# Eight-core FFT-mixing and expert-convolution block: gates formed during the next image, first product by thirds over eight PSUM banks, folded second normalisation

## The chip, the cores and the metric

The kernel runs on the 8 cores of one Trainium2 chip, each with its own program data and no exchange between them. The metric is the device time of the slowest core in microseconds; of several runs the median. A core has TensorE (PE in the profile, its weight loads PEld), VectorE (DVE), ScalarE (ACT), GpSimd (POOL), and SyncE (SP), on which this kernel issues every DMA. Each engine takes its instructions in order; semaphores tie them together.

## The reference, cut to what matters

```python
def _L0_conv_ref(x, ...):                       # 16 images of 32 x 32 pixels, 384 channels
    h = einsum('bhwc,cm->bhwm', x, w_pw1)       # 384 -> 768
    h = star_scale * maximum(h, 0.0) ** 2 + star_bias
    f = rfft2(h, axes=(1, 2), norm='ortho')     # 8 blocks of 96 channels
    o1 = relu(complex block product of f with w1, + b1)
    o2 = softshrink(complex block product of o1 with w2, + b2)
    y = irfft2(o2) + h
    return einsum('bhwm,mc->bhwc', y, w_pw2)    # 768 -> 384

def _L1_conv_ref(x, ...):
    xc = conv1x1(x, conv1_w) + conv1_b          # 384 -> 16
    pooled = mean(xc, axis=(2, 3))
    s = pooled @ H_w.T + H_b                    # 4 scores for each image
    g = softmax over the two largest of s, 0 elsewhere
    experts = [resize(conv3x3(resize(xc, 2**i), convl_w) + convl_b) for i in range(4)]
    out = sum(experts[e] * reshape(g, (E, B))[e])   # a plain reshape of (B, E): gates of other images too
    return conv1x1(out, conv2_w) + conv2_b      # 16 -> 384

x = x + _L0_conv_ref(_gn(x), ...)               # _gn: group norm, 32 groups, no weights
x = x + _L1_conv_ref(_gn(x), ...)
```

## The kernel before

A core runs six images, one after the other (`iteration(b)` on every engine, `NI` = 6). Images 0 to 3 (`NGATE` = 4) only give the scores from which this core's gates come; images 4 and 5 are its own, and their results go out. The order on every engine is written out by hand, and so is every semaphore wait; the program is unrolled.

Products are exact to fp32 by halves: a value is split into an upper and a lower half (fp32r), and a product is hi·hi + hi·lo + lo·hi, three matmuls of 384 columns.

One image passes through these stages. **Front**: VectorE takes statistics (`bn_front`), TensorE averages them over groups (`group_mean`, one product for the mean, one for the variance), GpSimd takes the root (`rstd`), VectorE normalises a third of the channels at a time (`normed`), ScalarE makes the upper half (`normed_hi`), VectorE the lower (`normed_lo`). **First product** `pw1(b, n)`: 16 steps of 9 matmuls, n = 8 m + t for tile t of 128 pixels and half m of the 768 channels, into two banks in turn (`front_bank`); ScalarE's `relu` empties each, GpSimd squares it (`square`), VectorE adds and subtracts neighbouring tiles (`fold_rows`). **Transforms** `transform(b, tile, parity)`: 12 groups of four products (eight passes), six of them beside the second half of the first product (`groups_beside`), six in the units; each needs all sums of its half (`hid_ready`) and the fold before it (`fold_sb`), since all use the same two banks. ScalarE copies one bank (`fold_copy`), VectorE folds (`fold`, `fold_even`), GpSimd takes the odd halves (`fold_odd`). **Units** u = 0 to 8: two block layers (`layer1_x`, `layer1_y`, one unit later `layer2_x`, `layer2_y`), ScalarE's `hidden`, GpSimd's `hidden_lo`, VectorE's `shrunk` and `real_columns`; ScalarE and GpSimd split the result (`mixed_hi`, `mixed_lo`). **Closing product** `pw2`: eight columns' groups `i`, in two halves of 9 matmuls each (`pw2_half`); VectorE empties them (`pw2_out`). In images 0 to 4 the group means of the next image's front stand between its groups. The inverse transform of an image runs in the next iteration: `columns` ahead of the first product, a round trip through memory, `inverse_rows` beside the second half of the first product, VectorE's `residual`, and the statistics `bn_x1` of the second normalisation.

Around the change, before:

- Start: GpSimd takes the first image's root and then splits all three thirds of `w_pw1`. TensorE takes the steps of the first product tile by tile, each over all three thirds of the channels. The stencil weights' products stand behind step 2, their reduction (`setup` on VectorE) behind the first pair of sums. The six transforms beside the product start at step 8. ScalarE's `signed_weights` (five instructions) stand behind step 13.
- In image 0, GpSimd splits two of the six parts of `w_pw2` in each of the units 5, 6 and 7, ScalarE one in each of units 1 to 6.
- Gates: in image 4 TensorE forms the pooled means and the scores in units 7 and 8; VectorE's order, mask, softmax and columns stand behind its last `shrunk`, ahead of the statistics of image 5's front; `pw2(4)` spreads the gates and waits for them.
- Image 5 (first own image finished): VectorE normalises x by thirds in unit 7 (`normed_x1`), TensorE's `conv1(0, ...)` stands in unit 8 between the x and y parts of layer 2, ScalarE and VectorE shift its result into the taps (`shifted`, `unshifted`), and `pw2(5)` waits for all eight taps ahead of its third group.
- Tail: inverse transform of image 5, its statistics, `normed_x1` again, `conv1(1, ...)`, the stencils of both images, `conv2` and twelve outputs.

## Time and profile before

| | us |
|---|---|
| median of 3 runs (854.17 to 857.48) | 856.49 |
| the profiled execution | 857.5 |
| its span on the slowest core, core 5 | 855.3 |
| spans of the eight cores | 845.5 to 855.3 |
| PE busy | 779.6 (91%) |
| DVE busy | 583.2 (68%) |
| POOL busy | 389.5 (46%) |
| ACT busy | 308.6 (36%) |

All times in rows are of core 5 and count from its first instruction. A row of a timeline gives start, duration, engine, line and operation, the tile written and those read, the shape of one instruction, how many follow each other, and in brackets how long the engine had been idle and what released it. The spans of matmuls are modelled at their ends and overlap; their starts are what counts. Line numbers are those of the kernel before.

### The profile page before, as it was taken

The page shows a single profiled execution, that of the slowest core. Times are in us where ns is not written, and L with a number is a line of the kernel's source. Part 1 is how long each engine was busy: PE and PEld are TensorE (multiplying, and loading weights), DVE is VectorE, ACT ScalarE, POOL GpSimd, SP SyncE. Part 2 cuts the span into 40 slices and gives each one's busy share as a digit, 9 for nine tenths or more (in the row PEclk, how much of TensorE's full clock was granted, in tenths as well). Part 3 has the DMA queues.
Part 4 walks back from the last instruction along what each step waited for, and adds up shares of the span by engine and source line. Part 5 has one row for each costly group of instructions (what it writes and reads, how often), then busy time and mean ns, then how long its engine had stood idle before and what let it go on. Part 6 is the DMA issues. An engine that isn't in the chain of part 4 may idle for free.

```text
span 855.3 us, 13299 instructions; the slowest of 8 cores (845.5 to 855.3 us)
## 1 busy us (share of the span) xinstructions
PE 779.6 (91%) x4834; PEld 662.3 (77%) x4834; DVE 583.2 (68%) x1419; ACT 308.6 (36%) x629; POOL 389.5 (46%) x554
## 2 busy tenths in 40 slices
PE   0899989999999999999999999999996999987986
PEld 0787659998769997779897779997776997765963
DVE  5676875457887367969277877388877377873474
ACT  2345441324452325443325443334431425442112
POOL 3347556146555246563346463455461346563000
PEclk9998998999999999999999999999997999988988
DMA  8402100410300601200602102402100700300003
GB/s 239 93 12 83 34 2 20 174 54 15 97 18 21 221 8 35 84 21 12 220 14 87 35 21 78 145 14 94 28 21 1 221 14 14 105 15 10 8 1 147
DMA packets 31668, 54.15 MB, mean 63 GB/s; under 512 B 9812, under 2 KB 21268, under 8 KB 31476
## 3 DMA queue, kind: packets, MB, share of 16 engines
q1 hardware_dynamic: 31604, 53.31, 21.1%
q8 instruction: 39, 0.64, 0.3%
q14 instruction: 25, 0.20, 0.1%
HBM read 32.25 MB, written 11.01 MB: 51 GB/s over the span
## 4 chain that ended last, share of the span: by engine, by line
PE 73%; DVE 15%; POOL 5%; ACT 3%; issue 2%; DMA 1%; SPq 0%; DVEq 0%; ACTq 0%; POOLq 0%
PE bank L597 7%; PE bank L681 6%; PE bank L617 6%; PE bank L682 6%; PE bank L683 6%; PE bank L586 5%; PE bank L588 5%; PE bank L587 5%; PE bank L627 4%; PE bank L660 4%; PE bank L765 3%; PE bank L725 3%; PE bank L647 3%; DVE stat L1150 2%; POOL mix_lo L1524 2%
## 5 line engine op out<-in xcount | busy, mean ns | idle before, releaser
L1502 POOL TENSOR_TENSOR hid<-hid 128x384 f32<-128x384 f32 x96 | 86.8, 904 | 194.5 <-ACT hid L918 194.5
L1517 POOL TENSOR_TENSOR mid_lo<-mid,mid_hi 128x288 fp32r<-128x288 f32 (+1 forms) x144 | 113.5, 793 | 130.7 <-ACT mid_hi L950 128.1
L681 PE MATMUL bank<-w_pw_hi,mix_hi 128*128 128x384 f32 x288 | 104.3, 362 | 19.0 <-POOL mix_lo L1524 10.5
L586 PE MATMUL bank<-w_pw_hi,xn_hi 128*128 128x384 f32 x288 | 102.9, 357 | 9.3 <-DVE xn_lo L1197 9.3
L1524 POOL TENSOR_TENSOR mix_lo<-mix_soft,mix_hi 128x512 fp32r<-128x512 f32 x72 | 90.0, 1289 | 42.0 <-ACT mix_hi L961 42.0
L682 PE MATMUL bank<-w_pw_lo,mix_hi 128*128 128x384 f32 x288 | 100.3, 348 | 0.0
L683 PE MATMUL bank<-w_pw_hi,mix_lo 128*128 128x384 f32 x288 | 100.3, 348 | 0.0
L617 PE MATMUL bank<-spec,w 96*128 96x288 f32 (+1 forms) x384 | 100.1, 404 | 0.0
L587 PE MATMUL bank<-w_pw_lo,xn_hi 128*128 128x384 f32 x288 | 97.6, 339 | 0.0
L588 PE MATMUL bank<-w_pw_hi,xn_lo 128*128 128x384 f32 x288 | 97.5, 339 | 0.0
L597 PE MATMUL bank<-tab,hid 128*128 128x136 f32 x576 | 83.6, 289 | 15.0 <-DVE hid L1075 8.1
L597 PEld LDWEIGHTS bank<-tab,hid 128*128 128x128 f32 x576 | 75.1, 193 | 28.3 <-issue 15.9
L918 ACT ACTIVATE hid<-bank 128x384 f32<-128x384 f32 x96 | 47.0, 491 | 132.8 <-PE bank L588 132.8
L1073 DVE TENSOR_TENSOR hid<-hid 128x384 f32<-128x384 f32 x48 | 28.1, 586 | 93.4 <-POOL hid L1502 93.4
L617 PEld LDWEIGHTS bank<-spec,w 96*128 96x128 f32 x384 | 70.6, 193 | 16.0 <-issue 4.2
L681 PEld LDWEIGHTS bank<-w_pw_hi,mix_hi 128*128 128x128 f32 x288 | 56.9, 197 | 25.8 <-issue 8.7
L948 ACT ACTIVATE mid<-bank,bias1x 128x288 f32<-128x288 f32 (+1 forms) x96 | 46.8, 487 | 81.9 <-PE bank L617 81.9
L1112 DVE SCALAR_TENSOR_TENSOR mix_soft<-bank,below_at,mix_soft 96x288 f32<-96x288 f32 (+1 forms) x144 | 71.6, 497 | 5.1
L1108 DVE SCALAR_TENSOR_TENSOR mix_soft<-bank,bias,spec 96x288 f32<-96x288 f32 (+1 forms) x144 | 70.4, 489 | 3.5 <-PE bank L660 3.4
L950 ACT ACTIVATE mid_hi<-mid 128x288 fp32r<-128x288 f32 (+1 forms) x144 | 62.0, 431 | 4.6
L586 PEld LDWEIGHTS bank<-w_pw_hi,xn_hi 128*128 128x128 f32 x288 | 55.0, 191 | 11.0 <-DVE xn_lo L1197 10.3
L647 PE MATMUL bank<-mid_hi,w2x_hi 128*96 128x288 f32 (+1 forms) x192 | 59.8, 311 | 3.5 <-POOL mid_lo L1517 2.5
(185 smaller groups left out, 1579.3 us busy)
## 6 DMA issues: line engine op xcount, KB each, us to landing
xin<-in_x SPq DMA_DIRECT2D x33, 512.0 KB, 5.5
by_row<-mix SPq DMA_DIRECT2D x40, 192.0 KB, 2.7
spec<-by_row SPq DMA_DIRECT2D x40, 192.0 KB, 3.8
spec<-spec SPq DMA_DIRECT2D x36, 136.0 KB, 2.3
mix_soft<-spec SPq DMA_DIRECT2D x36, 72.0 KB, 2.0
mix_soft<-spec SPq DMA_DIRECT2D x36, 64.0 KB, 2.0
x_last<-in_x SPq DMA_DIRECT2D x3, 512.0 KB, 6.6
out<-xin SPq DMA_DIRECT2D x6, 256.0 KB, 2.3
```

Source lines behind the costliest of these rows:

```text
L586: mm(o, hi, w_pw1_hi[:, k, cols], start=(k == 0), stop=False)
L587: mm(o, hi, w_pw1_lo[:, k, cols], start=False, stop=False)
L588: i = mm(o, xn_lo[:, k, t], w_pw1_hi[:, k, cols], start=False, stop=(k == KC - 1))
L597: i = mm(col_bank[t // 2][:, t % 2 * 2 * NFOLD:(t % 2 + 1) * 2 * NFOLD], hid_m[m][:, 2 * t + 1 - parity, j * P:(j + 1) * P], fold_table_sb ...
L617: t = mm(o, w1_of[r][:, kb, 0:P], spec[:, slot(kb), r, lo:hi], start=(r == 0), stop=(r == 1))
L647: mm(o, w2x_hi[:, kb, cols], upper, start=True, stop=False)
L681: mm(o, hi, w_pw2_hi[:, k, :], start=(k == 0), stop=False)
L682: mm(o, hi, w_pw2_lo[:, k, :], start=False, stop=False)
L683: t = mm(o, lo, w_pw2_hi[:, k, :], start=False, stop=(k == 2 * HT - 1))
L1502: g.tensor_tensor(r, r, r, ALU.mult).then_inc(square_sb, 1)
L1517: g.tensor_tensor(mid_lo[at_], mid[at_], mid_hi[u // 4][at_], ALU.subtract).then_inc(mid_lo_sb, 1)
L1524: g.tensor_tensor(kept_of(mix_lo[tile], half), kept_of(mix_soft[tile], half), kept_of(mix_hi[:, tile], half), ALU.subtract).then_inc(mix_s ...
```

## The change

- First image: `pw1_by_thirds` takes the first 8 steps third by third, all eight tiles of a third behind one another, each tile into its own of the eight banks. GpSimd splits only the first third of `w_pw1`, ahead of the root; VectorE splits the others between its normalising steps. The star parameters are loaded ahead of x's last third, and their product stands behind the group means. The stencil weights' products move behind step 8, their reduction on VectorE behind the first half's sums, ahead of the first fold. Its six transforms stand beside steps 10 to 15 in place of 8 to 13.
- Image 0: ScalarE's upper halves of `w_pw2` go to units 1 to 3, two in each; GpSimd's lower halves to units 2 to 6.
- Later images: `inverse_rows` stands ahead of the transform of its step; the last `fold_rows` ahead of the second `bn_x1`.
- `pw2`: the second halves of three groups are taken part by part (k outside, i inside), then those of four; the second group mean stands behind 18 matmuls in place of 27, and VectorE's `variance` ahead of its first outputs.
- Gates: pooled means at the start of image 5, scores behind its step 0, VectorE's steps between its sums, the spread in unit 7.
- Second normalisation of the own images: the weights of `conv1` are scaled by the root, its bias takes the mean's product (`mean_through`, `own_bias`), and x goes in as it is. In image 5 `conv1` moves behind the last unit, and the group that waits for the taps becomes the fifth of five.
- Tail: the last stencils are cut in parts, `conv2` goes by halves of the pixels over six banks.

```diff
+        stencil_bank, conv2_bank = bank[4:6], bank[6:8] + bank[0:4]
...
-        def groups_beside(n):
+        def groups_beside(b, n):
+            g = n - NT - (0 if b else 2)
+            return [divmod(g, 2)] if 0 <= g < 2 * HT else []
...
+            def pw1_by_thirds():
+                for k in range(KC):
+                    pe.wait_ge(xn_ready, k + 1)
+                    if k == 0:
+                        pe.wait_ge(w_pw1_sb, 1)
+                    else:
+                        pe.wait_ge(w_pw1_rest_sb, k)
+                    for t in range(NT):
+                        if (k, t) == (0, 5):
+                            pe.wait_ge(setup_dve, 2)
+                        o, hi = bank[t][:, 0:HM], xn_hi[:, k, t * P:(t + 1) * P]
+                        mm(o, hi, w_pw1_hi[:, k, 0:HM], start=(k == 0), stop=False)
+                        mm(o, hi, w_pw1_lo[:, k, 0:HM], start=False, stop=False)
+                        i = mm(o, xn_lo[:, k, t], w_pw1_hi[:, k, 0:HM], start=False, stop=(k == KC - 1))
+                        if k == KC - 1:
+                            i.then_inc(pw1_ps, 1)
...
             def pw2(b):
-                for j in range(2, len(FIRST_ORDER)):
+                for j in (2, 3, 4, 5, 6) if b < NI - 1 else (3, 4, 5, 6, 2):
                     pw2_first(b, j)
...
-                if b == NGATE:
-                    spread_gates()
-                    pe.wait_ge(gates_read, 1)
-                for j, i in enumerate(OUT_ORDER[:-1]):
-                    pw2_half(b, i, 1)
-                    if b < NI - 1 and j == 0:
+                for k in range(HT, 2 * HT):
+                    for i in OUT_ORDER[0:3]:
+                        pw2_part(b, i, k)
+                    if b < NI - 1 and k == HT:
                         group_mean(b + 1, mv[:, :, 0], mv1, gm1_ps, small_bank)
-                    if b < NI - 1 and j == 2:
+                    if b < NI - 1 and k == HT + 1:
                         group_mean(b + 1, around, chain1, gv1_ps, small_bank)
+                for k in range(HT, 2 * HT):
+                    for i in OUT_ORDER[3:7]:
+                        pw2_part(b, i, k)
...
+            def mean_through(j, to):
+                pe.wait_ge(scaled, j + 1)
+                for k in range(KC):
+                    i = mm(to[0:SK, 8:9], c1w_of[j][:, k, :], group_avg, start=(k == 0), stop=(k == KC - 1))
+                i.then_inc(mean_ps, 1)
...
-                for n in range(NT):
+                if not tail:
+                    pw1_by_thirds()
+                if b == NGATE + 1:
+                    pool_images()
+                for n in range(NT) if tail else ():
                     pw1(b, n)
-                    if not tail and n == 2:
...
-                        stencil_weights(range(E))
+                    if b == NGATE + 1 and n == 0:
+                        gate_scores()
                 for n in range(NT, 2 * NT):
                     pw1(b, n)
                     if (b, n) == (0, NT):
-                        pe.wait_ge(setup_dve, 4)
-                    for group in groups_beside(n):
-                        transform(b, *group)
+                        pe.wait_ge(stencils_in, 16 * 2)
+                        pe.wait_ge(relu_sb, 7)
+                        stencil_weights(range(E))
+                        pe.wait_ge(setup_dve, 3)
                     if tail and n - NT < 2 * KC:
                         inverse_rows(b - 1, n - NT)
+                    for group in groups_beside(b, n):
+                        transform(b, *group)
...
-                    if own >= 0 and last:
-                        conv1(own, 0)
-                        pe.wait_ge(soft_sb, 4 * UNITS * b + 4 * (UNITS - 1))
-                        conv1(own, 1)
+                    if b == NGATE + 1 and u == 7:
+                        pe.wait_ge(var2, b)
+                        spread_gates()
...
+                if own >= 0:
+                    conv1(own, 0)
+                    pe.wait_ge(soft_sb, 4 * UNITS * b + 4 * (UNITS - 1))
+                    conv1(own, 1)
                 pw2(b)
... (ScalarE)
-                    if not tail and 1 <= u <= 2 * HT:
-                        w_pw2_upper(u - 1)
+                    for k in range(2 * (u - 1), 2 * u) if not tail and 1 <= u <= HT else ():
+                        w_pw2_upper(k)
+                act.wait_ge(l2_ps, 4 * UNITS * (b + 1))
                 if own >= 0:
                     shifted(own, 0)
+                mixed_hi(b, UNITS - 2)
+                if own >= 0:
                     shifted(own, 1)
... (VectorE)
+            def scaled_conv1(j):
+                dve.wait_ge(rstd2, NGATE + j + 1)
+                v.tensor_scalar(c1w_of[j][:, :, :], c1w_sb[:, :, :], group_rstd, None, ALU.mult).then_inc(scaled, 1)
...
+                if b == NGATE + 1:
+                    pooled_out()
+                    gate_order()
+                    gate_mask()
                 for n in range(1, NT - 1, 2):
                     fold_rows(b, n)
-                    if not tail and n == 1:
-                        setup()
+                    if b == NGATE + 1 and n == 3:
+                        gate_softmax()
+                        gate_columns()
                 fold_rows(b, NT - 1)
                 for n in range(NT, 2 * NT):
+                    if (b, n) == (0, NT):
+                        stencils_out()
...
+                            fold_rows(b, 2 * NT - 1)
                             bn_x1(b - 1, 1)
-                            fold_rows(b, 2 * NT - 1)
...
+            star_out()
             normed(0, 0)
+            w_pw1_rest(1)
+            normed_lo(0, 0)
             normed(0, 1)
-            normed_lo(0, 0)
+            w_pw1_rest(2)
+            normed_lo(0, 1)
             normed(0, 2)
-            normed_lo(0, 1)
             normed_lo(0, 2)
+            scaled_tables()
... (GpSimd)
-                    if not tail and u >= 5:
-                        for k in range(2 * (u - 5), 2 * (u - 4)):
-                            w_pw2_rest(k)
+                    for k in {2: (0,), 3: (1,), 4: (2,), 5: (3, 4), 6: (5,)}.get(u, ()) if not tail else ():
+                        w_pw2_rest(k)
...
+            g.tensor_tensor(w_pw1_lo[:, 0, :], w_pw1_in[:, 0, :], w_pw1_hi[:, 0, :], ALU.subtract).then_inc(w_pw1_sb, 1)
             rstd(0, var1, rstd1)
-            for k in range(KC):
-                pool.wait_ge(split_hi, k + 1)
-                g.tensor_tensor(w_pw1_lo[:, k, :], w_pw1_in[:, k, :], w_pw1_hi[:, k, :], ALU.subtract).then_inc(w_pw1_sb, 1)
```

## Rows read from the trace of the kernel before

**Rows 1.** Waits of PE: engine, line waited for; us in total, times, longest.

```profile
PE bank L681 <- POOL mix_lo L1524: 10.5, 16, 2.4
...
PE bank L681 <- ACT xn_place L982: 5.0, 1, 5.0
PE bank L791 <- DVE gate_tmp L1256: 4.7, 1, 4.7
```

**Rows 2.** Stretches: length, busy us (count) of each engine, PEclk, DMA share, GB/s.

```profile
128.40:135.20 6.80, 6.44 (x21) 5.83 (x21) 0.66 (x2) 0.00 (x0) 5.39 (x5) 0.50 0.14 33
304.00:428.00 124.00, 119.84 (x780) 104.15 (x779) 89.04 (x222) 47.88 (x99) 62.34 (x91) 1.00 0.22 65
643.80:654.00 10.20, 5.04 (x17) 4.97 (x18) 6.85 (x20) 0.00 (x0) 1.19 (x1) 0.50 0.00 0
```

**Rows 3.** Timeline of VectorE, the first image's front.

```profile
13.54 0.17 DVE L1173 TENSOR_TENSOR gst<-gst 128x3 f32<-128x3 f32 x1
...
15.48 3.95 DVE L1190 TENSOR_SCALAR mid<-xin,gst 128x512 f32<-128x512 f32 x2 [0.74 <-POOL gst L1533]
...
21.77 1.21 DVE L1197 TENSOR_TENSOR xn_lo<-mid,xn_hi 128x1024 fp32r<-128x1024 f32 x1
23.02 1.00 DVE L1190 TENSOR_SCALAR mid<-xin,gst 128x512 f32<-128x512 f32 x2
```

**Rows 4.** Timeline of GpSimd in the same stretch.

```profile
15.42 5.69 POOL L1568 TENSOR_TENSOR w_pw_lo<-hid,w_pw_hi 128x768 fp32r<-128x768 f32 x3
```

**Rows 5.** Timeline of TensorE: first matmul, transforms (L597) of several images, inverse rows (L765).

```profile
23.04 0.69 PE L586 MATMUL bank<-w_pw_hi,xn_hi 128*128 128x384 f32 x1 [8.49 <-DVE xn_lo L1197]
...
67.43 2.18 PE L597 MATMUL bank<-tab,hid 128*128 128x136 f32 x8 [1.32 <-DVE hid L1075]
...
303.70 1.19 PE L597 MATMUL bank<-tab,hid 128*128 128x136 f32 x8 [1.11 <-DVE hid L1075]
304.74 1.05 PE L765 MATMUL bank<-tab,spec 128*128 128x128 f32 x8
...
332.53 1.17 PE L597 MATMUL bank<-tab,hid 128*128 128x136 f32 x8 [0.72 <-DVE mix L1085]
...
551.32 1.19 PE L597 MATMUL bank<-tab,hid 128*128 128x136 f32 x8 [1.11 <-DVE hid L1075]
...
686.60 1.19 PE L597 MATMUL bank<-tab,hid 128*128 128x136 f32 x8 [1.11 <-DVE hid L1075]
```

**Rows 6.** Timeline of ScalarE: first and last of the five signed weights.

```profile
59.22 0.83 ACT L997 ACTIVATE w<-w 96x768 f32<-96x768 f32 x1
...
62.90 0.83 ACT L1002 ACTIVATE w2y_hi<-spec 128x768 fp32r<-128x768 f32 x1
```

**Rows 7.** Page, part 5: GpSimd's squares (busy, mean ns | idle before).

```profile
L1502 POOL TENSOR_TENSOR hid<-hid 128x384 f32<-128x384 f32 x96 | 86.8, 904 | 194.5 <-ACT hid L918 194.5
```

**Rows 8.** Timeline of VectorE in the first image and in images 1 and 2.

```profile
32.91 1.34 DVE L1334 TENSOR_TENSOR mix<-bank,mix 96x240 f32<-96x240 f32 x4
...
45.19 0.44 DVE L1083 TENSOR_TENSOR mix<-bank,mix 128x272 f32<-128x272 f32 x1 [1.78 <-ACT mix L935]
...
48.01 0.43 DVE L1083 TENSOR_TENSOR mix<-bank,mix 128x272 f32<-128x272 f32 x1
...
271.18 1.21 DVE L1173 TENSOR_TENSOR gst<-gst 128x3 f32<-128x3 f32 x1
...
327.28 0.81 DVE L1073 TENSOR_TENSOR hid<-hid 128x384 f32<-128x384 f32 x1 [1.18 <-POOL hid L1502]
...
328.76 2.46 DVE L1150 BATCH_NORM_STATS2 stat<-xin 128x6 f32<-128x512 f32 x4
```

**Rows 9.** Timeline of GpSimd: lower halves in image 1 and in unit 7 of image 5.

```profile
264.82 7.55 POOL L1524 TENSOR_TENSOR mix_lo<-mix_soft,mix_hi 128x512 fp32r<-128x512 f32 x6 [4.88 <-ACT mix_hi L961]
...
756.54 1.60 POOL L1517 TENSOR_TENSOR mid_lo<-mid,mid_hi 128x256 fp32r<-128x256 f32 x2 [2.08 <-ACT mid_hi L950]
758.43 2.74 POOL L1517 TENSOR_TENSOR mid_lo<-mid,mid_hi 128x256 fp32r<-128x256 f32 x1 [0.29 <-ACT mid_hi L950]
```

230 lines of the change are left out of this document (120 added, 110 removed).

## The prediction

> **What bounds the kernel now.** I read the waits of TensorE first [rows 1], then the table of stretches with the granted clock [rows 2], then the timelines of single engines at the places that the change touches. TensorE is the bound of nearly all of it: in a late image it is busy for 119.84 of 124 us at full clock [rows 2]. So only three things can give time back: pauses of TensorE, work that is done at the lower of its two clock levels (1.2 in place of 2.4 GHz, shown as 0.50), and the two ends. The pauses sit in few places: before the closing product (16 waits for GpSimd's lower halves, 10.5 us in all, two of them 2.4 long), for the shifted taps in the last image (5.0), for the gates at the end of image 4 (4.7) [rows 1]. After each long pause the clock is low for a while: rows 2 has two such stretches; three more, 66.9 to 73.8, 763.3 to 770.1 and 780.3 to 787.1 us, look the same (in the last two PE is busy for 6.4 and 5.1 of 6.8 us at 0.50). I sum against the profiled execution, 857.5 us with a span of 855.3 on core 5; it is 1.0 above the median of the three runs, 856.5.
>
> **First image, start.** Before, the first normalisation of a third took 3.95 us and the third one 1.00 [rows 3]: GpSimd's three subtractions for the weights' lower halves ran beside the first, 5.69 us, 1.9 each [rows 4]. Now GpSimd makes one of them, ahead of the root, and VectorE the other two, between its own steps. GpSimd's one begins when the first upper half is there (12.8) and ends near 14.5. In that time lies VectorE's squared deviation (L1173): 0.17 us where GpSimd was idle [rows 3], 1.21 us in a late image, where it ended at 272.39 and GpSimd's chain at 272.37 [rows 8, 9]. So I let it wait until 14.5, 0.8 later, and the root comes at 16.2. From there: normalise 1.0, lower weights 0.95 (three quarters of the 1.21 for 1024 columns [rows 3]), lower half 1.2 after ScalarE's upper half: the first third is ready at 19.6 instead of 23.04 [rows 5]. Bounds: 18.8 without the wait, 20.2 if the star's load, now ahead of the third load of x, moves that by its 0.5.
> The Trainium skill (SBUF — State Buffer, "Who interferes with whom") says that a VectorE instruction with two SBUF inputs and a GpSimd one that reads SBUF exclude each other for a whole instruction. By that rule the start is the 19.6 above; by the 0.17 row alone it would be 18.8.
> Product by thirds: 72 matmuls of 384 columns. Before they stood 0.32 apart until 29.4, at the low clock, and 0.173 from there. With 23 slow ones (the clock rising as long after the first as on most cores, 7.4) and 49 fast ones they end at 35.5. The eight tiles now end in its last third, one each 0.52 us, faster than GpSimd squares them (0.90 mean [rows 7], which I take as 0.97 here, where VectorE's sums run beside all of them): squares 32.6 to 40.4, the last sum 41.6, so the first transform starts at 41.6, when the products of tiles 8 to 10 and the stencil weights (1.0) are done. Before it started at 43.55 with the product of tile 8 alone done.
> From there VectorE is the bound, not TensorE: the stencil reduction now stands ahead of its folds (four products, 1.34 us [rows 8], and a reduction about as long: 2.6), then 1.15 a pair of sums and 2.8 a fold with its even half (45.19 to 48.01 [rows 8]). The second transform waits until 46.2, some 2.2 us. Then ScalarE's signed weights (59.22 to 63.7, 4.4 us [rows 6]) stand as before in the way, now ahead of two fold copies as well: the sixth transform waits 2.4 us, and the seventh starts near 63.7 instead of 67.43 [rows 5]. Gain **3.7**. The low clock that followed this place before (66.9 to 73.8) I leave as it is, since the new pauses are as long. Bounds: 6.5 if it goes, and a loss of 1 if two such stretches come.
>
> **First image, end.** GpSimd's last two lower halves of w_pw2 leave the unit ahead of the closing product; its slack in units 2 to 6 hides them, as ScalarE's doubled upper halves are hidden in units 1 to 3, where it waits for TensorE. The 2.4 us wait becomes the ordinary one, (10.5 − 2 × 2.4) / 14 = 0.41, two short ones behind it return, so 1.4 is gained; and the low stretch at 128.4 (PE busy 6.44, so 3.2 lost [rows 2]) goes. I take **4.4**; bounds 1.4 (the stretch stays) and 4.6.
>
> **Images 1 to 5, the middle.** The inverse rows move ahead of the transform. The first transform waits 1.11 us for the hidden sums, and the inverse rows took 0.9 behind it [rows 5]: they now lie in that pause. 5 × 0.89 = **4.45** gained; their inputs had landed by then.
> The last sum of hidden rows moves ahead of the second statistics step. Nothing is gained: VectorE sat idle 1.18 us there for GpSimd's square [rows 8], long enough for that step. The step (2.46 / 4 = 0.61 [rows 8]) goes behind the sum, and the fold for which TensorE waits 0.72 us at 332.53 [rows 5] is behind all statistics. So 5 × 0.61 = **3.05** is lost; bounds 0 and 3.1.
> In the closing product three columns' groups go k by k, and the second group mean comes after 18 matmuls, not 27, so 1.56 earlier, at 272.0 in the image of rows 8. What it needs comes at 272.6, behind the squared deviation held at 271.18 [rows 8] by GpSimd's chain of 7.55 us [rows 9]. Its wait stops TensorE's queue: the rest of the closing product is behind it. 5 × 0.55 = **2.75** lost; bounds 0 and 3. The outputs of the closing product come later (the first 2.3 us, the fourth 2), but the five that the next stage needs are there 0.6 before it.
>
> **Gates.** From one first transform to the next a late image takes (551.32 − 303.70) / 2 = 123.81 us, image 4 686.60 − 551.32 = 135.28 [rows 5]: 11.5 more, pauses and the low stretch at 643.8 to 654.0 [rows 2]. The gates now form beside the product of image 5, where VectorE has four sums of 1.15 to make in eight products of 1.56, so 7.9 us free, and they are wanted 60 us later. The small products move along, 0.8. Gain **10.7**; bounds 10.7 and 6.0 (the 4.7 us for which TensorE waited come back whole).
>
> **Last image.** VectorE no longer normalises 3 × 1024 columns in unit 7, beside which GpSimd's last subtraction took 2.74 us in place of 0.80 [rows 9]: weights of 288 columns are scaled instead. 1.5 of the pause and 3.2 of the low stretch (763.3) go. The first convolution goes behind the last unit, and five groups of the closing product (7.8 us) stand between it and the wait for the taps; ScalarE needs some 5 us (an estimate) from its first tap to its last, three upper halves between them. So the 5.0 [rows 1] goes, with 2.5 of the low stretch (780.3). Against it 0.8 for the mean's and the gates' products: **11.4**; bounds 6 (one stretch stays) and 12.
> **Tail.** The three normalisations (2.3 us) go, but a stencil that lay beside them goes behind the convolution; three or four outputs end the chain, not six. By the durations of the tail's timeline: **1.2** gained; bounds −2 and 3.
>
> Sum: −3.7 − 4.4 − 4.45 + 3.05 + 2.75 − 10.7 − 11.4 − 1.2 = −30.05; 857.5 − 30.05 = 827.5, and 826.5 against the median.
>
> **Rivals.** (a) The two losses of images 1 to 5 are not there (VectorE has slack that I don't see): 826.5 − 5.8 = 820.7. For: both rest on sub-microsecond order; against: the rows of the waits. (b) The longer pause at 332.53 (1.3 in place of 0.72) lets the clock fall in some images: a low stretch costs up to 3.4 [rows 2], half of five make 8.5: 835. Against: the 1.11 us pauses of before had none behind them. (c) The first image gains nothing, since VectorE is the bound of its middle and the new pauses bring a low stretch: 832. (d) The change doesn't do what it says: the gates stop the sums of image 5 and their 4.7 us come back: 831.2. Against: 16 small steps and 7.9 us to make them in.
> (e) Slower than before: products that go round eight, three or four banks make TensorE's work so broken that the clock stays low. It decides from nine stretches of 3.4 us lost, which is the whole gain; ten, two in each late image, give 860.5. Against: both layers go round banks too, and 304 to 428 us is granted 1.00 [rows 2].
> The Trainium skill (TensorE: Matmul & The Clock Gate, "A second HAM failure mode: psum-queue depth-cycling") tells of a kernel whose clock went up and down since it cycled through banks. That is rival (e); the stretch at 1.00 speaks against it here.
>
> **How the numbers follow.** Forecast 0.43, (a) 0.17, (b) 0.17, (c) 0.10, (d) 0.06, (e) 0.03; 0.04 for gains past the bounds. Range 816 to 842: down to (a) with the better start, up to (b) with three or four stretches; it leaves out (e) and the ends. 0.5% (4.3 us) is about what a measurement can tell from no change: faster 0.95, within 0.02, slower 0.03.
>
> **What would show it.** First third's matmul near 19.6, seventh transform near 64; no low stretch near 128, 644, 763 and 780 (shifted); late images of 123.6 to 124.5 us from transform to transform, with a pause of 0.5 before the second group mean and 1.3 before the transform of unit 1; image 4 as long as image 3. It is wrong if images 1 to 3 differ by over 1.5 us from 123.8, or if low stretches come where I see none.

## The result and the profile after

The changed kernel takes 831.4 us (median of 4 runs, 830.21 to 833.78). Beside it the kernel before took 855.33 us (4 runs, 854.0 to 857.48): a ratio of 0.9721, 95% interval 0.9689 to 0.9754, so 23.9 us less; 30.0 were forecast, from the median of 856.5 that was known then. The time lies inside the range of 816 to 842. The profiled execution took 830.2 us with spans of 825.6 to 828.1 on the eight cores; before they lay between 845.5 and 855.3.

The head of the page after: busy time of each engine, and the granted clock over the span.

```profile
span 827.9 us, 13332 instructions; the slowest of 8 cores (825.6 to 828.1 us)
PE 767.1 (93%) x4846; PEld 651.1 (79%) x4846; DVE 595.5 (72%) x1419; ACT 308.7 (37%) x629; POOL 391.6 (47%) x552
PEclk9999999999999999999999999999999999999989
```

The clock is lower only at the end. The stretches of [rows 2] have their counterpart in this view of core 5 (start and end; length; busy time and count of PE, PEld, DVE, ACT, POOL; clock; DMA share; GB/s):

```profile
125.00:140.00 15.00, 15.00 (x99) 14.67 (x98) 10.34 (x33) 3.35 (x6) 10.14 (x9) 1.00 0.12 28
304.00:428.00 124.00, 119.64 (x776) 103.69 (x775) 91.62 (x222) 47.63 (x99) 63.58 (x90) 1.00 0.22 65
600.00:700.00 100.00, 96.23 (x613) 85.45 (x613) 74.77 (x185) 36.91 (x75) 49.69 (x63) 1.00 0.20 61
700.00:790.00 90.00, 86.75 (x587) 71.98 (x586) 58.80 (x162) 34.54 (x72) 36.94 (x51) 1.00 0.12 34
799.20:806.00 6.80, 5.51 (x13) 2.98 (x14) 1.98 (x5) 0.00 (x0) 0.55 (x1) 0.50 0.00 0
```

On core 5 no stretch at 0.50 is left near 128, 644, 763 or 780; the one of the tail stays. Cores 1 and 4 have one of 3.4 us at 622, in the closing product of image 4. Among PE's waits on core 5 [rows 1], those for the taps and for the gates are gone, GpSimd's lower halves stay, all short, and VectorE's folds (L1138) are the largest item:

```profile
PE bank L619 <- DVE mix L1138: 15.4, 15, 1.8
PE bank L702 <- POOL mix_lo L1598: 7.0, 16, 0.5
```

PE's timeline after, core 5, answering to [rows 5]: the first matmul, the first, seventh and eighth transforms (L619) of the first image, and the first transforms of images 1, 2, 3, 4 and 5:

```profile
19.30 0.69 PE L607 MATMUL bank<-w_pw_hi,xn_hi 128*128 128x384 f32 x1 [3.75 <-DVE xn_lo L1250]
...
41.89 1.19 PE L619 MATMUL bank<-tab,hid 128*128 128x136 f32 x8 [1.84 <-DVE hid L1128]
...
63.71 1.19 PE L619 MATMUL bank<-tab,hid 128*128 128x136 f32 x8
...
68.09 1.17 PE L619 MATMUL bank<-tab,hid 128*128 128x136 f32 x8 [1.46 <-DVE mix L1138]
...
172.91 1.09 PE L619 MATMUL bank<-tab,hid 128*128 128x136 f32 x8
...
297.43 1.09 PE L619 MATMUL bank<-tab,hid 128*128 128x136 f32 x8
...
421.61 1.19 PE L619 MATMUL bank<-tab,hid 128*128 128x136 f32 x8 [0.22 <-DVE hid L1128]
...
545.90 1.19 PE L619 MATMUL bank<-tab,hid 128*128 128x136 f32 x8
...
671.01 1.19 PE L619 MATMUL bank<-tab,hid 128*128 128x136 f32 x8 [0.22 <-DVE hid L1128]
```

From one to the next: 124.52, 124.18 and 124.29 us for images 1 to 3 (123.81 before), and 545.90 to 671.01 for image 4, which is 125.11 (135.28 before). Core 5 against core 5 (span 855.34 before, 827.13 after), step by step:

| step | forecast | measured on core 5 | read from |
|---|---|---|---|
| start, up to the seventh transform | −3.7 | −3.72 | 67.43 to 63.71 |
| from there to the first group mean of image 1 | −4.4 | −4.23 | 79.06 to 74.83 |
| middle of images 1 to 5 (inverse rows, order of the last sum, second mean) | +1.35 | +2.8 | what the other rows leave |
| gates | −10.7 | −10.6 | image 4: 135.28 to 125.11, less the 0.5 of the row above |
| last image up to the first product of the tail | −11.4 | −11.5 | 125.92 to 114.23, less its share of the middle |
| tail | −1.2 | −0.9 | 42.8 to 41.9 |
| sum | −30.05 | −28.2 | |

So 1.8 of the miss lie in the sum. The rest is how the sum was tied to the metric, and is taken up behind the experiments.

### The profile page after: what moved, and what is told of

It is laid out like the page before. It is cut to its first block, busy times and chain, and to the rows that moved or that the text cites. A ratio compares the mean times of both kernels' runs of the same rounds, so it can differ in the third digit from the quotient of the medians.

```text
span 827.9 us, 13332 instructions; the slowest of 8 cores (825.6 to 828.1 us)
## 1 busy us (share of the span) xinstructions
PE 767.1 (93%) x4846; PEld 651.1 (79%) x4846; DVE 595.5 (72%) x1419; ACT 308.7 (37%) x629; POOL 391.6 (47%) x552
## 4 chain that ended last, share of the span: by engine, by line
PE 63%; DVE 17%; issue 6%; POOL 6%; DMA 3%; ACT 3%; SPq 1%; DVEq 0%; POOLq 0%; ACTq 0%
PE bank L619 6%; PE bank L639 5%; PE bank L702 5%; PE bank L704 5%; PE bank L703 5%; PE bank L649 4%; PE bank L590 4%; PE bank L592 4%; PE bank L591 4%; PE bank L682 4%; POOL mix_lo L1598 4%; PE bank L751 3%; PE bank L791 3%; PE bank L669 2%; DVE stat L1203 2%
## 5 line engine op out<-in xcount | busy, mean ns | idle before, releaser
L1576 POOL TENSOR_TENSOR hid<-hid 128x384 f32<-128x384 f32 x96 | 89.7, 938 | 193.8 <-ACT hid L968 193.8
L702 PE MATMUL bank<-w_pw_hi,mix_hi 128*128 128x384 f32 x288 | 100.2, 348 | 7.0 <-POOL mix_lo L1598 7.0
L619 PE MATMUL bank<-tab,hid 128*128 128x136 f32 x576 | 82.2, 285 | 18.4 <-DVE mix L1138 15.4
L704 PE MATMUL bank<-w_pw_hi,mix_lo 128*128 128x384 f32 x288 | 96.8, 336 | 0.0
L703 PE MATMUL bank<-w_pw_lo,mix_hi 128*128 128x384 f32 x288 | 96.8, 336 | 0.0
L619 PEld LDWEIGHTS bank<-tab,hid 128*128 128x128 f32 x576 | 72.1, 190 | 31.0 <-issue 21.3
L590 PE MATMUL bank<-w_pw_hi,xn_hi 128*128 128x384 f32 x264 | 93.2, 353 | 0.0
L592 PE MATMUL bank<-w_pw_hi,xn_lo 128*128 128x384 f32 x264 | 88.7, 336 | 0.0
L591 PE MATMUL bank<-w_pw_lo,xn_hi 128*128 128x384 f32 x264 | 88.6, 336 | 0.0
L1126 DVE TENSOR_TENSOR hid<-hid 128x384 f32<-128x384 f32 x48 | 35.3, 736 | 64.9 <-POOL hid L1576 64.4
L985 ACT ACTIVATE mix<-bank 128x272 f32<-128x272 f32 x72 | 28.7, 398 | 101.7 <-PE bank L619 101.6
```

What stands on the lines that cost most here:

```text
L590: mm(o, hi, w_pw1_hi[:, k, cols], start=(k == 0), stop=False)
L591: mm(o, hi, w_pw1_lo[:, k, cols], start=False, stop=False)
L592: i = mm(o, xn_lo[:, k, t], w_pw1_hi[:, k, cols], start=False, stop=(k == KC - 1))
L619: i = mm(col_bank[t // 2][:, t % 2 * 2 * NFOLD:(t % 2 + 1) * 2 * NFOLD], hid_m[m][:, 2 * t + 1 - parity, j * P:(j + 1) * P], fold_table_sb ...
L702: mm(o, hi, w_pw2_hi[:, k, :], start=(k == 0), stop=False)
L703: mm(o, hi, w_pw2_lo[:, k, :], start=False, stop=False)
```

## The experiments

Eleven kernels. The kernel before beside them had a median of 857.2 us (x1 to x4), 856.9 (x5 to x8 and x11) and 863.4 (x9, x10), so the ratio to it is what compares. Line numbers of other kernels differ by a few. All rows are of core 5 where no other core is named.

### The middle of images 1 to 5: three terms by themselves

**x4: the kernel before with the inverse rows moved alone.**

```diff
                     pw1(b, n)
+                    if tail and n - NT < 2 * KC:
+                        inverse_rows(b - 1, n - NT)
                     for group in groups_beside(n):
                         transform(b, *group)
-                    if tail and n - NT < 2 * KC:
-                        inverse_rows(b - 1, n - NT)
```

> The kernel before with one part alone: inverse rows ahead of the transform of their step, images 1 to 5. By the prediction 0.89 an image, 4.45 in all: image from first transform to first transform 123.81 to 122.9, 851.0. Rival (VectorE's chain of residuals, sums and statistics is what ends last at unit 1, so TensorE arrives 0.87 earlier at unit 1 and waits there for what it gained): pause of unit 1 from 0.72 to 1.2 or 1.5, image 123.3 to 123.6, and 853 to 854.5.

852.4 us, ratio 0.9951 (0.9936 to 0.9966): 4.2 us. On core 5 the images that the edit touches take 123.34 us, so 0.47 are gained and not 0.89, 2.35 in five images. The rest of the 4.2 lies elsewhere and was not traced to its place; low stretches of 3.4 us in the closing products of images 1 to 3, worth 1.5 each, stand on one core of x4's profile and on five of that of the kernel before. PE's timeline of x4, the first and the seventh transform of image 2 and the eighth's beginning:

```profile
302.23 0.50 PE L597 MATMUL bank<-tab,hid 128*128 128x136 f32 x2 [0.22 <-DVE hid L1075]
...
326.94 1.19 PE L597 MATMUL bank<-tab,hid 128*128 128x136 f32 x8 [0.44 <-DVE hid L1075]
330.59 0.59 PE L597 MATMUL bank<-tab,hid 128*128 128x136 f32 x3 [0.72 <-DVE mix L1085]
```

TensorE comes 0.9 earlier to the seventh transform, and waits there 0.44 for the last sum of hidden rows, a wait that the kernel before did not have. The rival has the mechanism (VectorE hands part of it back), though ahead of the seventh transform, not of the eighth. That is why the change moved the sum forward.

**x1: the changed kernel with the sum behind the second statistics step again.**

```diff
-                            fold_rows(b, 2 * NT - 1)
                             bn_x1(b - 1, 1)
+                            fold_rows(b, 2 * NT - 1)
```

> The changed kernel with one thing undone: the last sum of hidden rows stands behind the second statistics step again. Theory of the prediction (the order itself costs one statistics step of 0.61 in images 1 to 5): TensorE's pause in unit 1 goes from 1.31 back to about 0.7, a late image from first transform to first transform from 124.3 to 123.7, the time from 831.4 to 828.4. Rival (VectorE has no idle time left ahead of that sum: 1.18 us idle before the change, none in the trace of the changed kernel, because TensorE comes 0.87 earlier out of the inverse rows; the longer pause is that gain handed back, and the order is neutral): pause still about 1.3 in all, part of it ahead of the transform before, image 124.3, time 831.4 within 1.5.

832.8 us, ratio 0.9733 (0.9708 to 0.9759): no difference in time that these runs could tell from the changed kernel. Without a low stretch the image goes from 124.29 to 123.97, so 0.32 and not 0.61. The 1.6 us that five images make don't appear in the time; five of the eight cores have a 3.4 us low stretch in a closing product here, two in the changed kernel's profile, and one such stretch takes 1.5 of it back. The seventh and the eighth transform of image 3 in x1:

```profile
447.85 1.19 PE L619 MATMUL bank<-tab,hid 128*128 128x136 f32 x8 [0.44 <-DVE hid L1128]
451.50 1.17 PE L619 MATMUL bank<-tab,hid 128*128 128x136 f32 x8 [0.72 <-DVE mix L1138]
```

The pause in unit 1 is 0.72 again, against 1.31 in the changed kernel, as the theory had it; but 0.44 of wait come back ahead of the seventh transform, as the rival had it. The order costs half of what I took.

**x2: the changed kernel with the second group mean behind 27 matmuls again.**

```diff
-                    if b < NI - 1 and k == HT + 1:
+                    if b < NI - 1 and k == HT + 2:
                         group_mean(b + 1, around, chain1, gv1_ps, small_bank)
```

> The changed kernel with the second group mean behind 27 matmuls of the closing product again instead of 18. Theory (TensorE's queue stops 0.5 to 0.6 for it, the stop is pure loss): the distance from the first group mean to the first column product goes from 13.58 to 12.95, a late image from 124.3 to 123.7, the time from 831.4 to about 828.3. Rival (what the wait takes is only moved: the normalised thirds come later and the next first product waits instead, or VectorE's outputs come later): image 124.3, time 831.4 within 1.

830.5 us, ratio 0.9696 (0.9674 to 0.9718); images of 123.67. In the changed kernel TensorE stands still for the mean, and VectorE's timeline names the place: the squared deviation (L1226) begins at 388.42 and ends with GpSimd's chain of 7.56 us, which began at 382.04.

```profile
389.88 0.38 PE L574 MATMUL bank<-gst,tab 128*128 128x3 f32 x2 [0.37 <-DVE gst L1228]
```

```profile
388.07 0.31 DVE L1224 TENSOR_SCALAR gst<-mv,gst 128x3 f32<-128x3 f32 x1
388.42 1.21 DVE L1226 TENSOR_TENSOR gst<-gst 128x3 f32<-128x3 f32 x1
```

In x2 the same product follows its neighbour without a stop:

```profile
390.18 0.34 PE L704 MATMUL bank<-w_pw_hi,mix_lo 128*128 128x384 f32 x1
390.35 0.28 PE L574 MATMUL bank<-gst,tab 128*128 128x3 f32 x2
```

0.62 an image, five times: 3.1, where 2.75 was forecast. In the images nothing behind it gave it back, and there the rival falls. The time alone doesn't decide: by the ratios it is 2.1 us less than that of the changed kernel, with intervals that overlap, and the median of 830.5 lies inside the rival's 831.4 within 1.

### The first image

**x7: the kernel before with the first weights split by GpSimd and VectorE, and the product still tile by tile.**

```diff
             normed(0, 0)
+            w_pw1_rest(1)
+            normed_lo(0, 0)
             normed(0, 1)
-            normed_lo(0, 0)
+            w_pw1_rest(2)
+            normed_lo(0, 1)
             normed(0, 2)
-            normed_lo(0, 1)
             normed_lo(0, 2)
... (GpSimd)
+            pool.wait_ge(split_hi, 1)
+            g.tensor_tensor(w_pw1_lo[:, 0, :], w_pw1_in[:, 0, :], w_pw1_hi[:, 0, :], ALU.subtract).then_inc(w_pw1_sb, 1)
             rstd(0, var1, rstd1)
-            for k in range(KC):
-                pool.wait_ge(split_hi, k + 1)
-                g.tensor_tensor(w_pw1_lo[:, k, :], ...).then_inc(w_pw1_sb, 1)
```

> The kernel before with one part of the start alone: GpSimd splits one third of the first weights ahead of the root, VectorE the others; the first product is still tile by tile. By the prediction's account of the start (the first third is ready at 19.6 instead of 23.04 and all behind it moves along): the seventh transform comes 3 us or more earlier, 853 where before has 856.5. Rival (tile by tile the first tile is finished only with the last third, whose lower half ends at 25.8 in the changed kernel and at 26.4 before; only the order by thirds turns the early first third into work): first matmul 3.5 earlier, first transform and end 0.5 earlier, 856.

857.5 us, ratio 1.0003 (0.9992 to 1.0014): nothing. PE's timeline of x7, the first tile's three thirds:

```profile
18.55 0.69 PE L589 MATMUL bank<-w_pw_hi,xn_hi 128*128 128x384 f32 x1 [5.26 <-DVE xn_lo L1200]
...
21.81 0.69 PE L589 MATMUL bank<-w_pw_hi,xn_hi 128*128 128x384 f32 x1 [1.94 <-DVE xn_lo L1200]
...
25.08 0.69 PE L589 MATMUL bank<-w_pw_hi,xn_hi 128*128 128x384 f32 x1 [1.94 <-DVE xn_lo L1200]
```

TensorE starts 4.5 earlier than in [rows 5] (1.3 of it because x landed earlier in this execution) and then waits for each next third; the third one starts at 25.08, against 26.43 in the kernel before, and 1.3 of that is the earlier x. So the split by itself brings nothing: the early first third is worth something only where there are eight tiles of it to do. In the change, split and order by thirds together bring 3.7 us; the order without the split was not tried.

**x3: the kernel before with the last weights split earlier.**

```diff
-                    if not tail and 1 <= u <= 2 * HT:
-                        w_pw2_upper(u - 1)
+                    for k in range(2 * (u - 1), 2 * u) if not tail and 1 <= u <= HT else ():
+                        w_pw2_upper(k)
...
-                    if not tail and u >= 5:
-                        for k in range(2 * (u - 5), 2 * (u - 4)):
-                            w_pw2_rest(k)
+                    for k in {2: (0,), 3: (1,), 4: (2,), 5: (3, 4), 6: (5,)}.get(u, ()) if not tail else ():
+                        w_pw2_rest(k)
```

> The kernel before with one part of the change alone: in image 0 the halves of the last weights are split earlier (ScalarE in units 1 to 3, GpSimd in units 2 to 6). By the prediction: the 2.36 us wait at 127.8 becomes 0.45, the low clock at 128.4 to 135.2 goes, image 0 ends 4.4 earlier, 851.0. By the trace of the changed kernel (39.77 us from the last transform to the first group mean there, 41.8 here with the half clock): a gain of about 3.5, 851.9, with a new wait of 0.4 to 0.7 in unit 2, where GpSimd's lower halves come behind the split. Rival: the clock falls elsewhere in image 0 instead (the low stretch at 67 is longer or comes later), and only 1.4 is left: 854.

852.7 us, ratio 0.9959 (0.9945 to 0.9973), 3.5 less. On core 5 image 0 is 2.92 shorter (136.34 to 133.42). The low stretch at 128 is gone and the 2.36 us wait is 0.45. But there are new waits, seen in PE's timeline of x3:

```profile
89.51 1.17 PE L597 MATMUL bank<-tab,hid 128*128 128x136 f32 x8 [1.12 <-DVE mix L1085]
...
100.38 0.33 PE L647 MATMUL bank<-mid_hi,w2x_hi 128*96 128x256 f32 x1 [0.41 <-DVE mix_soft L1112]
```

The first was 0.46 before, the second did not exist; together with what stands by them they cost 1.27 (the wait is 1.91 shorter, the stretch from the seventh transform to the closing product only 0.64). VectorE's fold in unit 2 shows why. In x3 one GpSimd subtraction of 1.06 us (85.09) lies beside it:

```profile
84.18 1.11 DVE L465 TENSOR_TENSOR spec<-mix 128x136 f32<-128x136 f32 x2
85.21 1.02 DVE L466 TENSOR_TENSOR spec<-mix 128x68 f32<-128x68 f32 x1
86.16 0.51 DVE L467 TENSOR_TENSOR spec<-mix 128x68 f32<-128x68 f32 x1
```

L466 took 0.50 in the kernel before at the same place. GpSimd had slack in that unit; VectorE, slowed beside it, had not. I had costed the move at nothing.

### The last image and the gates

**x6: the kernel before with the first convolution behind the last unit**, x still normalised in unit 7.

```diff
-                    if own >= 0 and last:
-                        conv1(own, 0)
-                        pe.wait_ge(soft_sb, 4 * UNITS * b + 4 * (UNITS - 1))
-                        conv1(own, 1)
...
+                if own >= 0:
+                    conv1(own, 0)
+                    pe.wait_ge(soft_sb, 4 * UNITS * b + 4 * (UNITS - 1))
+                    conv1(own, 1)
                 pw2(b)
...
-                for j in range(2, len(FIRST_ORDER)):
+                for j in (2, 3, 4, 5, 6) if b < NI - 1 else (3, 4, 5, 6, 2):
                     pw2_first(b, j)
```

(ScalarE's and VectorE's shifts move along as in the change.)

> The kernel before with one part of the last image's change alone: the first convolution behind the last unit, the group that waits for the taps last of five; x is still normalised in unit 7. By the prediction the 5.0 us wait and 2.5 of the low stretch behind it go, 7.5 in all: 849 where before has 856.5; the wait of 2.45 in front of the closing product of image 5 with its low stretch stays. Rival 1 (the wait for the taps only becomes shorter, as ScalarE's three upper halves stand between the taps): 2 to 3 us of wait stay and the clock still falls: 852 to 854. Rival 2 (the clock falls anyway behind the 2.45 us wait and stays low longer): 851 to 852.

848.3 us, ratio 0.9899 (0.9878 to 0.9920). On core 5 image 5, from its first transform to the tail's first product, goes from 125.92 to 118.50: 7.4 where 7.5 was forecast. The stretches of x6 from the closing product's wait on, with clock 0.50 in the first and 1.00 and a PE without a pause in the second:

```profile
761.50:768.30 6.80, 6.42 (x22) 5.91 (x22) 1.20 (x3) 0.00 (x0) 5.31 (x5) 0.50 0.15 35
768.30:800.00 31.70, 31.70 (x184) 28.22 (x184) 12.90 (x39) 7.45 (x15) 7.56 (x6) 1.00 0.05 12
```

Both rivals fall. The remaining 4.1 of the 11.5 belong to the scaled weights: the first of these stretches, still there in x6, is gone in the changed kernel. That part by itself was not tried.

**x11: the changed kernel with the gates formed all at once in image 5.**

```diff
                     if b == NGATE + 1 and n == 0:
                         gate_scores()
+                    if b == NGATE + 1 and n == 1:
+                        spread_gates()
...
                     gate_mask()
+                    gate_softmax()
+                    gate_columns()
+                    gates_out()
                 for n in range(1, NT - 1, 2):
                     fold_rows(b, n)
-                    if b == NGATE + 1 and n == 3:
-                        gate_softmax()
-                        gate_columns()
```

(The spread in unit 7 goes, and ScalarE's exponential moves to its step 0.)

> The changed kernel with the gates still formed in image 5, but all at once: VectorE's steps in one chain ahead of its first sum, and TensorE's spreading product behind step 1 of the first product instead of unit 7, so that TensorE's queue waits for the chain as it did in image 4 before the change. Theory of the prediction (the 10.7 us came from TensorE's queue standing still for the gates, 4.7 and 3.4 before, and from the low clock behind it; where they are formed matters little): a stop of 2.5 to 4 us in front of the spreading product (a chain of about 5 us and 0.8 of products, beside it one step of 1.56), a stretch at the lower level behind it worth 1.5 to 2.9, 835.5 to 838.5. Rival (it is the place beside the statistics of the next front, not the wait, that was dear): no more than 1 us: 832.

837.7 us, ratio 0.9751 (0.9698 to 0.9803): 2.6 us more than the changed kernel by the ratios, in the direction of the theory, with intervals that overlap. The trace is plainer. TensorE's stop, core 6, and the stretch behind it:

```profile
662.92 0.33 PE L817 MATMUL bank<-diag_sb,ones 4*96 4x8 f32 x2 [2.06 <-DVE diag_sb L1312]
```

```profile
664.60:668.00 3.40, 3.40 (x13) 3.40 (x12) 0.41 (x1) 0.49 (x1) 0.83 (x1) 0.50 0.94 273
```

That stretch is there on seven of the eight cores. From image 4's first transform to image 5's it takes 129.3 on core 6 and 127.8 on core 2, where the clock stays up, against 125.1: the stop costs 2.6, the clock 1.5. The stop is 2.06 where 2.5 to 4 were expected. The rival, no more than 1 us, falls: a queue that stands still and the low clock behind it cost 4.2 here. How much of the 10.6 of the change came from the gates' old place by itself was not tried.

### Pauses made longer

**x8: the changed kernel with idle reductions on VectorE in unit 0 of images 2, 3 and 4** (one, two, four; their results are not used).

```diff
+                            for n in {2: range(0, 1), 3: range(1, 3), 4: range(3, 7)}.get(b, ()):
+                                v.tensor_reduce(junk[:, n:n + 1], x_of(b - 1)[:, 0, :], AX.X, ALU.max)
                             aggregate(b - 1, bn2, mv2)
```

> The changed kernel with idle reductions of 1024 columns (about 1.1 us each) on VectorE behind the statistics in unit 0: one in image 2, two in image 3, four in image 4. TensorE's pause in unit 1 becomes about 2.4, 3.5 and 5.7 us there. Theory of the prediction (after each long pause the clock is low for a while; 1.3 is too short, 4.7 and 5.0 before the change were long enough): a stretch at the lower level behind at least the 5.7, each worth 2 to 3.4; 831.4 + 7.7 + 3 to 6 = 842 to 845. Rival (what brings a low stretch is not the length of one pause but several close to each other, as at the closing products): no low stretch in units 1 and 2, 839.

847.9 us, ratio 0.9903 (0.9874 to 0.9931). The pauses on core 4 and the stretches at 0.50 behind them:

```profile
327.43 1.17 PE L620 MATMUL bank<-tab,hid 128*128 128x136 f32 x8 [2.30 <-DVE mix L1139]
...
455.42 1.93 PE L620 MATMUL bank<-tab,hid 128*128 128x136 f32 x7 [3.43 <-DVE mix L1139]
...
588.61 1.70 PE L620 MATMUL bank<-tab,hid 128*128 128x136 f32 x6 [5.68 <-DVE mix L1139]
```

```profile
328.70:332.10 3.40, 3.40 (x16) 2.34 (x15) 2.08 (x9) 1.28 (x3) 0.71 (x2) 0.50 0.01 2
455.00:461.80 6.80, 6.38 (x26) 5.03 (x27) 2.35 (x10) 1.29 (x3) 1.27 (x3) 0.50 0.00 0
584.70:595.00 10.30, 6.39 (x26) 5.03 (x27) 5.80 (x17) 1.29 (x3) 1.28 (x3) 0.50 0.01 2
```

Over the eight cores: behind 2.3 us a stretch of 3.4 on six, of 6.8 on one, none on one; behind 3.4 us 6.8 on seven and 3.4 on one; behind 5.7 us 6.8 on five and 10.2 or 10.3 on three (the longer ones begin while TensorE still waits). Behind the 1.31 us pauses of the changed kernel there is none in 40 (five images, eight cores). The cost is read from the distance to the next transform, 4.84 us at full clock: 6.38 with the stretch of 3.4 on core 4, 7.79 with that of 6.8, so 1.5 and 2.9. The theory holds for these pauses, shorter ones than I had taken for long. The rival is not out, however: besides them six of the eight cores have 3.4 us low stretches in the closing products of images 1 to 4, eleven in all, where TensorE only makes three waits of 0.47, 0.38 and 0.45 us in a row. With them the time, 847.9, lies above the 842 to 845 that the pauses were to give. So both a long pause and short ones close to each other can come ahead of a low stretch.

### A version that is faster than both

**x5: the second mean of x2, and the statistics spread over units 0 and 1.**

```diff
                         if u == 0:
                             fold_rows(b, 2 * NT - 1)
-                            bn_x1(b - 1, 1)
-                            for n in range(2, 2 * KC):
-                                bn_x1(b - 1, n)
-                            aggregate(b - 1, bn2, mv2)
+                        for n in {0: (1, 2), 1: (3, 4)}.get(u, ()):
+                            bn_x1(b - 1, n)
...
                         fold_even(b, group[0])
                     if tail:
+                        if u == 1:
+                            bn_x1(b - 1, 5)
+                            aggregate(b - 1, bn2, mv2)
```

> The changed kernel with the second group mean behind 27 matmuls and, in images 1 to 5, the statistics split: behind the last sum two steps, two behind the first fold of unit 1, the last with the aggregation behind its second fold. Theory (the 1.31 us pause in unit 1 is only VectorE's 3.05 us of statistics ahead of the fold that frees the banks): the pause falls to 0.2 or less, a late image from 124.3 to 122.4 to 122.7 (0.6 for the mean, 1.1 or more for the pause), the time from 831.4 to 822 to 824. Rival (VectorE is the bound of that stretch as a whole, so the pause moves to the next transforms in units 1 and 2): a late image 123.4 or more, 827.

825.1 us, ratio 0.9626 (0.9604 to 0.9649). The eighth transform follows without a wait on core 5, 27.2 us behind the image's first (28.66 in the changed kernel), and images without a low stretch take 122.1 to 122.5 where nothing else waits:

```profile
444.33 1.17 PE L619 MATMUL bank<-tab,hid 128*128 128x136 f32 x8
```

By the images the rival falls. The time lies 1.1 above the 822 to 824 of the theory: six of the eight cores have one or two low stretches of 3.4 us in closing products, the slowest, core 7, two. What is late next shows on some cores, here core 7: the inverse rows, now ahead of the transform, wait for the round trip through memory.

```profile
295.56 1.16 PE L791 MATMUL bank<-tab,spec 128*128 128x128 f32 x8 [1.65 <-DMA spec<-by_row]
```

**x9: x5, with the stencil reduction ahead of the fifth fold and GpSimd's lower halves of the last weights in units 5 and 6.**

```diff
-                    if (b, n) == (0, NT):
+                    if (b, n) == (0, 2 * NT - 2):
                         stencils_out()
...
-                    for k in {2: (0,), 3: (1,), 4: (2,), 5: (3, 4), 6: (5,)}.get(u, ()) if not tail else ():
+                    for k in {5: (0, 1, 2), 6: (3, 4, 5)}.get(u, ()) if not tail else ():
                         w_pw2_rest(k)
```

> As x5_stats_spread, and two things in the first image: the reduction of the stencil weights (2.6 us of VectorE) stands ahead of the fifth fold in place of the first, where VectorE waits 2.5 us for ScalarE's signed weights; and GpSimd's lower halves of the last weights go to units 5 and 6, three in each, in place of units 2 to 6. Theory for the first: the 1.77 us wait ahead of the second transform goes and the seventh starts about 1.8 earlier. Theory for the second (what cost 1.2 us in x3_w_pw2_alone was GpSimd's subtraction in units 2 and 3 against VectorE's fold copies and reductions; in units 5 and 6 VectorE reads PSUM mostly): the waits of 1.13 and 0.41 ahead of the last transform and of layer 2 go, 1.1 back. Together 822 where x5_stats_spread has 825. Rival: VectorE bounds that part of the first image as a whole, the wait comes back ahead of the fifth or the eighth transform, and GpSimd's six subtractions are late for the closing product again: 824 or more.

818.2 us, ratio 0.9488 (0.9474 to 0.9503): 5.1% below the kernel before, against 2.8% for the change. That kernel took 863.4 beside x9, more than in the other sets; against their 856.9 it would be 4.5%. Image 0 takes 127.0 on core 5 where the changed kernel takes 131.0. The second, fifth and sixth transforms of x9:

```profile
45.28 1.16 PE L619 MATMUL bank<-tab,hid 128*128 128x136 f32 x8
...
54.06 1.17 PE L619 MATMUL bank<-tab,hid 128*128 128x136 f32 x8 [0.55 <-DVE mix L1138]
58.54 1.17 PE L619 MATMUL bank<-tab,hid 128*128 128x136 f32 x8 [1.75 <-DVE mix L1138]
```

The wait of 1.77 ahead of the second is gone, and the sixth waits 1.75 as before. The reduction lies in VectorE's wait for ScalarE, and the wait ahead of the last transform is back to 0.46. None of the eight cores has a low stretch ahead of the tail.

**x10: the same base, with ScalarE's signed weights spread instead** over steps 8 to 11.

```diff
-                    if not tail and n == NT + 5:
-                        signed_weights()
+                    if not tail and n < NT + 4:
+                        signed_weights(n - NT)
```

> As x5_stats_spread, with GpSimd's lower halves of the last weights in units 5 and 6, and ScalarE's signed weights (five instructions, 4.4 us in one row) spread over its idle time beside steps 8 to 11; the stencil reduction stays ahead of the first fold. Theory: the 1.75 us wait ahead of the fifth of the transforms beside the product goes, the others stay (1.84, 1.77); with 1.1 for the last weights, 822 where x5_stats_spread has 825. Rival: VectorE is late anyhow, as the idle time of 2.5 us that it had there is taken by the stencil reduction's backlog, and the wait only moves to the eighth transform: 823.5 or more.

820.7 us, ratio 0.9506 (0.9491 to 0.9520): as good within the intervals. The second transform waits 1.76 and the sixth does not wait (57.66, 2.69 behind the fifth); the eighth waits 1.46 as before. The wait that I called the fifth's in these expectations is the sixth's, counted from one. Image 0 takes 127.0 on core 5, as in x9; six of the eight cores have one low stretch of 3.4 us in a closing product. The two repairs were not combined.

## Why the prediction came out as it did

**Right in size.** *Start, 3.7:* the seventh transform was forecast near 63.7 and comes at 63.71, the first at 41.6 and comes at 41.89, the first third at 19.6 and comes at 19.30. In between two steps miss and cancel, which is luck. The clock rises 5.1 us behind the first matmul, not 7.4, so the squares begin at 31.32 and not at 32.6. But a pair of sums takes 2.2 us beside them, not 1.15, so VectorE is the bound of that half in GpSimd's place: its eight instructions fill 32.96 to 41.83. The wait of 0.8 for GpSimd's subtraction is there, 0.9 long, one instruction earlier than I put it: on core 5 the subtraction of the group average takes 1.12, on core 0, where VectorE came to it before GpSimd began, 0.23.

```profile
12.87 1.12 DVE L1224 TENSOR_SCALAR gst<-mv,gst 128x3 f32<-128x3 f32 x1
```

The Trainium skill (SBUF — State Buffer, "Who interferes with whom") lets a tensor_scalar in its two-port modes take the ports that VectorE shares with GpSimd, too, and says that the one that comes first decides; the two cores agree with that. *Gates, 10.7:* 10.6; x11 shows the mechanism with 4.2 of them, the rest is read from the two waits (4.7 and 3.4) and the stretch of 10.2 in the kernel before. *Last image, 11.4:* 11.5, of which x6 shows 7.4 for the convolution's place. *Second group mean, 2.75:* 3.1 by the images of x2. *Tail, 1.2:* 0.9.

**Wrong: the inverse rows, 4.45.** The step said that they fill a pause of 1.11 and that 0.89 an image is won. They fill it, but TensorE then reaches the seventh transform ahead of VectorE's last sum: x4 shows 0.47, 2.35 in all. What was late next was not looked for at that place. The step also said that "their inputs had landed by then"; in images 1 and 2 of core 5 the inverse rows wait 0.46 and 0.47 for the round trip through memory.

```profile
171.92 1.16 PE L791 MATMUL bank<-tab,spec 128*128 128x128 f32 x8 [0.46 <-DMA spec<-by_row]
```

**Wrong: the order of the last sum, 3.05.** x1 gives 0.32 an image, 1.6 in all. The pause in unit 1 is 1.31 as forecast (1.3), yet half of it is time that the earlier sum saves ahead of the seventh transform. The two errors are of one kind, and of opposite sign: together 1.4 was forecast and 0.8 came. The row on the middle in the table is 1.4 worse than forecast; 1.0 of that are these terms and the mean (2.35 − 1.6 − 3.1 = −2.35 against −1.35). The other 0.45 fits the two waits for the round trip: the first transforms of images 1 and 2 come 0.33 later behind their first group mean than those of images 3 and 4. No run separates it.

**Right sum, wrong parts: end of the first image, 4.4.** x3 shows what the step missed: "its slack in units 2 to 6 hides them" held for GpSimd and not for VectorE beside it, 1.27 lost. The low stretch at 128 was worth 2.8, not 3.2 (the stretch of TensorE's timeline from the closing product to the group mean, 18.72 before and 16.44 after, with 0.48 of short pauses added). Against that the low stretch at 66.9, which I left as it was, is gone; it makes the 1.3 by which the 4.23 exceed x3's 2.92. Why it is gone was not tried: the pauses there are no shorter, and x11, whose first image is that of the change, has one at 67.3 on core 6.

**The tie to the metric.** The sum was made on core 5 of an execution of 857.5, and I took the new median to lie 1.0 below the new profile's time. But that execution was the longest of the four of before, and core 5 the slowest there, with low stretches of 6.8 us at 66.9, 763 and 780 where core 4 had 3.4 (core 4 had one more, 3.4 at 377.5). After the change core 5 gained 28.2, the slowest core is core 2 with 828.1, so 1.0 more than core 5, and the median lies 1.2 above the profiled execution. 1.8 in the sum, 1.0 for the core, and 2.2 for the median make the 4.9 us between 826.5 and 831.4.

**The rivals.** (a) falls with x1 and x2: both losses are real, one of half the size. (b) falls for these pauses: they are 1.31 and no stretch follows them; x8 shows that behind 2.3 it would have held. (c) falls with the 63.71. (d) falls with the 125.11 of image 4; x11 shows what it would have looked like. (e) falls: with products over eight, three and four banks the clock of 304 to 428 us is 1.00 on all eight cores. The Trainium skill (TensorE: Matmul & The Clock Gate, "A second HAM failure mode: psum-queue depth-cycling") tells of a clock that goes up and down with the short idle times between groups of matmuls where a kernel cycles through banks; here it stays up from 26 to 797 us on six cores and falls once, for 3.4 us, on the other two, behind waits for GpSimd that the kernel before has too.

## What to carry to other kernels

When a queue's wait is removed, follow the engine to the next place where it meets the others, and look there for who ends last: twice here half of a gain or a loss was at that next place. Slack of an engine is no cover for work that slows a busy engine beside it (L466 went from 0.50 to 1.02 in x3); in x9 the same work in units 5 and 6 gave 0.67 us of the loss back. And make the sum on a core and an execution that are typical: a slowest core has low-clock stretches which the change then seems to remove. Count such stretches on all cores before a gain of 1 or 2 us is read from the time: in x1 and x5 they can have hidden a part of one.

## What was not expected of the hardware

The length of a pause alone does not tell whether the clock falls. In the changed kernel's profile there is no stretch at 0.50 behind 40 pauses of 1.31 us, nor behind those of 1.46 to 1.84 in the first image, on any core; behind 2.06 us (x11) and 2.3 us (x8) there is one on seven of eight cores. But x5, with the same first image, has one on core 2 at 43.1, at the pause of 1.84; and the kernel before has one at 66 to 69 on seven of its eight cores, at pauses of 0.97 and 1.32 us. A stretch can also stand behind nothing but the three waits of about half a microsecond in a closing product, as on core 1 of the changed kernel; the rows are the last of the three waits and the stretch:

```profile
622.40 0.51 PE L702 MATMUL bank<-w_pw_hi,mix_hi 128*128 128x384 f32 x1 [0.46 <-POOL mix_lo L1598]
```

```profile
622.60:626.00 3.40, 3.40 (x12) 3.40 (x12) 0.56 (x2) 0.00 (x0) 3.40 (x3) 0.51 0.27 65
```

Image 4 takes 126.69 there, against 125.13 on the cores without it. Of the 40 closing products of images 0 to 4 on eight cores the clock fell in 2 here, in 5 of x1, in 9 of x5 and in none of x9, at waits of the same length; what decides between them no run here shows. A stretch costs less than half its length: 1.5 us for 3.4 and 2.9 for 6.8 in x8. And two engines that work beside each other both pay: GpSimd's squares in the first image take 1.02 us (mean of eleven from 31.32 on) in place of the 0.83 of one at 28.36 in the kernel before with VectorE idle, and VectorE's sums beside them twice the 0.56 and 0.56 that they take alone in the changed kernel at 295.87 and 296.46:

```profile
32.96 1.17 DVE L1126 TENSOR_TENSOR hid<-hid 128x384 f32<-128x384 f32 x1 [6.44 <-POOL hid L1576]
34.16 1.06 DVE L1128 SCALAR_TENSOR_TENSOR hid<-hid 128x384 f32<-128x384 f32 x1
```
